# Conditioned attention with zero-padded queries and values, convolution on TensorE, expert tiles over more banks, one block

**Profiler page.** The page is one execution under the profiler, slowest core; times in us unless marked ns, Lnnn a source line. Parts: engine busy times, 40 slices in busy tenths (PEclk is TensorE's granted clock), DMA queues, the critical chain, the costliest instruction groups (busy, mean ns, idle before and its releaser), DMA issues.

```text
span 678.7 us, 11047 instructions
## 1 busy us (share of the span) xinstructions
PE 468.1 (69%) x3753; PEld 363.8 (54%) x3753; DVE 350.4 (52%) x827; ACT 269.8 (40%) x729; POOL 212.3 (31%) x212
## 2 busy tenths in 40 slices
PE   2778697875888882767676775758888478574622
PEld 2556475663777771546555664636667256351311
DVE  2187877646353534520001005783754668988853
ACT  0324344422465641214443544213676355323322
POOL 1425435145142315460004004644122522434100
PEclk9999798985899995659988999776999768865555
DMA  9630000001153441025567663001555100000000
GB/s 320 181 105 2 0 2 1 1 1 41 53 156 91 138 125 47 24 87 170 167 182 194 194 176 92 12 27 29 157 160 153 35 10 1 4 1 0 5 4 8
DMA packets 79014, 53.58 MB, mean 79 GB/s; under 512 B 14608, under 2 KB 72912, under 8 KB 78704
## 3 DMA queue, kind: packets, MB, share of 16 engines
q1 hardware_dynamic: 76432, 48.37, 24.8%
q0 software_dynamic: 2048, 4.20, 2.1%
q10 hardware_dynamic: 480, 0.32, 0.2%
HBM read 44.34 MB, written 8.52 MB: 78 GB/s over the span
## 4 chain that ended last, share of the span: by engine, by line
PE 34%; DVE 23%; issue 10%; ACT 9%; POOL 4%; SPq 2%; another core or an unknown queue 2%; DMA 1%; POOLq 0%; DVEq 0%; ACTq 0%
PE PS L749 6%; PE PS L739 4%; DVE cond_ptbd L1164 4%; PE PS L1277 4%; PE PS L723 3%; PE PS L1245 2%; ACT hid L820 2%; DVE arena L1570 2%; PE PS L735 2%; PE PS L1523 2%; DVE arena L1736 1%; PE PS L1065 1%; PE PS L1268 1%; ACT arena L1693 1%
## 5 line engine op out<-in xcount | busy, mean ns | idle before, releaser
L1019 POOL TENSOR_TENSOR cond_kbd<-cond_qkv,const 128x2048 f32<-128x2048 f32 x16 | 59.6, 3724 | 19.4 <-ACT cond_qkv L1106 13.7
L749 PE MATMUL PS<-expert_w,hid 128*128 128x128 f32 x360 | 56.0, 294 | 13.1 <-ACT hid L820 10.5
L749 PEld LDWEIGHTS PS<-expert_w,hid 128*128 128x128 f32 x360 | 46.9, 199 | 22.3 <-issue 20.3
L820 ACT ACTIVATE hid<-PS,expert_b 128x128 f32<-128x128 f32 x120 | 37.5, 365 | 45.3 <-PE PS L739 28.2
L665 POOL DMA_INDIRECT picked<-slots_y,place_u x32 | 31.3, 977 | 74.7 <-DMA slots_y<-slot_y 65.9
L1164 DVE STREAM_TRANSPOSE cond_ptbd<-cond_sm 32x512 f32<-32x512 f32 x64 | 45.0, 703 | 2.4 <-PE PS L1077 1.2
L723 PE MATMUL PS<-slot_xT,expert_w 128*128 128x128 f32 x240 | 40.1, 292 | 7.5 <-issue 6.2
L812 ACT ACTIVATE hid<-PS,expert_b 128x128 f32<-128x128 f32 x120 | 37.6, 367 | 16.3 <-PE PS L723 14.8
L970 DVE SCALAR_TENSOR_TENSOR acc<-picked,weight,acc 128x128 f32<-128x128 f32 x8 | 2.8, 350 | 76.9 <-issue 70.3
L739 PE MATMUL PS<-hid,expert_w 128*128 128x128 f32 x240 | 36.1, 297 | 8.8 <-ACT hid L812 4.3
L1077 PE MATMUL PS<-cond_ptbd,cond_vbd 128*32 128x128 f32 x512 | 22.6, 332 | 24.0 <-DVE cond_ptbd L1164 24.0
(11 more groups left out here) (278 smaller groups left out, 1080.4 us busy)
## 6 DMA issues: line engine op xcount, KB each, us to landing
expert_w<-in_moe_w_dram SPq DMA_DIRECT2D x90, 256.0 KB
expert_w<-in_moe_w_dram SPq DMA_DIRECT2D x60, 128.0 KB
slot_x<-slots_x SPq DMA_DIRECT2D x60, 64.0 KB
slots_y<-slot_y SPq DMA_DIRECT2D x60, 64.0 KB
slots_x<-zeros SPq DMA_DIRECT2D x2, 960.0 KB, 6.4
rot_qk<-in_attn_qk_dram SPq DMA_DIRECT2D x1, 1024.0 KB, 8.2
arena<-in_attn_qk_dram SPq DMA_DIRECT2D x1, 1024.0 KB, 8.8
expert_b<-in_moe_b_dram SPq DMA_DIRECT2D x60, 2.0 KB
```

Of the source, the lines that this page charges most:

```text
L749: mm = nc.tensor.matmul(full(MO_[job], 2 * P, 3 * P), hid[:, i % 2, c, :], W[i % WB][:, lo + E * (c - first):lo + E * (c - first) + E], st ...
L820: ins = nc.scalar.activation(hid[:, i % 2, 2 + c, :], full(MB_[job_of(i)[0]], P * c, P * c + P), ACT.Relu, bias=WBIAS[i % WB][:, 2 + c:3 + c])
L1019: nc.gpsimd.tensor_tensor(ckbd[:], cqkv[s][:, P:2 * P].unsqueeze(1).to_broadcast([P, CH, P]), k["headmask"].unsqueeze(2).to_broadcast([P, ...
```

**Timings so far.**

| | before |
|---|---|
| profiled execution, time / span | 680.54 us / 678.7 us |
| PE busy | 468.1 us (69%), 3753 matmul instructions |
| DVE busy | 350.4 us (52%) |
| ACT busy | 269.8 us (40%) |
| POOL busy | 212.3 us (31%) |
| mean granted TensorE clock | 0.825 |
| chain that ended last, by engine | PE 34%, DVE 23%, issue 10%, ACT 9%, POOL 4% |
| PE / DVE busy, 300 to 340 us | 29.40 us / 0.00 us, clock 0.90 |
| PE / DVE busy, 580 to 620 us | 25.63 us / 34.02 us, clock 0.69 |
| PE / DVE busy, 620 to 650 us | 16.45 us / 25.79 us, clock 0.50 |
| PE / DVE busy, 650 to 679 us | 7.42 us / 11.68 us, clock 0.50 |

**Task.**

```python
x = x + rotary_attn(cond_attn(x, mask, cond))                  # 16 heads of 64 in the rotary one
x = x + experts0(quaternion_rotation(x, cond))                 # 8 experts, 2 of them per token, hidden 512
x = x + log_attn(experts1(x, cond))                            # experts 128 -> 256 -> 256 -> 128, then 8 heads of 128
x = x + bit_ffn(cond_attn2(x, mask, cond))

def cond_attn(x):                                              # 16 heads of 8
    q, k, v = heads(x @ Wq.T), heads(x @ Wk.T), heads(x @ Wv.T)
    attn = softmax(where(mask, -inf, q @ k.T / sqrt(8)))
    out = merge(attn @ v) @ Wo.T
    xn = out / rms(out) * rms_scale
    shift, sc = split(silu(cond) @ Wc.T + bc)
    return xn * (1 + sc) + shift

def bit_ffn(x):                                                # act_quant: 8 bits a row; weight_quant: -1, 0, 1
    h = act_quant(x) @ weight_quant(w1).T                      # 128 -> 512
    h = silu(depthwise_conv1d(h, conv_w, conv_b))              # 3 taps over the 32 positions, zero padding
    return act_quant(h) @ weight_quant(w2).T                   # 512 -> 128
```

**Change tried.** Cond attention: the keys are spread into 4 copies and no longer 16, the values into one copy a sequence; the queries are copied into a zero-padded tile of their own, in four ScalarE copies of 32 rows; scores are sixteen matmuls of 128 columns where they were four of 512; the probabilities are turned in one VectorE instruction over 128 rows where there were four over 32; the output projection is four matmuls where it was one. These tiles now have two buffers. Bit FFN: the quantised x is turned and shifted by one matmul against three shift matrices, a matmul of one row adds the bias, and three fp32 matmuls of 512 columns with weights multiplied by the taps give the convolution's result with tokens on the partitions; silu is a tanh on ScalarE and one multiplication on VectorE; the steps that transposed, scaled, padded and added taps are gone. Expert tiles use banks 0 to 7 by two tables, and in jobs 1 and 2 the second half of the relus runs on VectorE. The level masks of log attention are applied to fewer columns. The first block's steps are steps of the main block, ordered with the others; the small loads go ahead of the large weight loads. TIMES has new planned times for every step, so the order of all engines changes.

```diff
-        MA_, MB_, MO_ = (1,) * 4, (7,) * 4, (7,) * 4
+        MT_, MA_ = ((1, 1), (2, 3), (2, 2), (1, 1)), ((1, 1), (0, 1), (0, 1), (1, 1))
+        MB_, MO_ = ((7, 7), (7, 4), (7, 7), (7, 7)), ((7, 7), (6, 5), (6, 6), (7, 7))
...
+        RELU_S = [i for i in range(JOBS * SLOTS) if i // SLOTS in (0, 3)]
+        RELU_V = [i for i in range(JOBS * SLOTS) if i // SLOTS in (1, 2)]
...
-        with nc.Block() as block:
-            @block.sync
-            def _(sp):
-
-                sp.dma_start(const[:], d["const"]).then_inc(loaded["const"], 16)
...
+        def first_loads(sp):
+            sp.dma_start(xres[:], d["x"].rearrange("(n p) e -> p n e", p=P)).then_inc(loaded["x"], 16)
+            sp.dma_start(const[:], d["const"]).then_inc(loaded["const"], 16)
+            sp.dma_start(cond_w[0][:], d["cond_w0"]).then_inc(loaded["cond_w0"], 16)
+
+            sp.wait_ge(loaded["small"], 16 * 4)
+            sp.dma_start(wqk_in, d["attn0_qk"]).then_inc(loaded["attn"], 16)
...
+            def relu_v(m):
+                i = RELU_V[m]
+                dve.wait_ge(m_b_ps, i + 1)
+                if i >= 2:
+                    dve.wait_ge(m_out_ps, i - 1)
+                for c in range(2):
+                    ins = nc.vector.tensor_scalar(hid[:, i % 2, 2 + c, :], full(bank_of(MB_, i), P * c, P * c + P), WBIAS[i % WB][:, 2 + c:3 + c], 0.0, ALU.add, ALU.max)
+                ins.then_inc(m_bv_ready, 1)
...
+                nc.gpsimd.tensor_tensor(cwo[layer][:], cond_w[layer][:, 3 * E:4 * E].unsqueeze(1).to_broadcast([P, HG, E]),
+                                        k["ofgroup"].unsqueeze(2).to_broadcast([P, HG, E]), ALU.mult).then_inc(c_wo_ready, 1)
...
             def spread_keys(n):
 
                 s = n % CS
                 pool.wait_ge(c_qkv_ready, base + n + 1)
-                if base + n:
-                    pool.wait_ge(c_scores_ps, base + n)
-                nc.gpsimd.tensor_tensor(ckbd[:], cqkv[s][:, P:2 * P].unsqueeze(1).to_broadcast([P, CH, P]),
-                                        k["headmask"].unsqueeze(2).to_broadcast([P, CH, P]), ALU.mult).then_inc(c_kbd_ready, 1)
+                if base + n >= CS:
+                    pool.wait_ge(c_oT_ps, base + n - CS + 1)
+                nc.gpsimd.tensor_tensor(ckx[s][:], ckv[s][:, 0:P].unsqueeze(1).to_broadcast([P, HG, P]),
...
             def spread_values(n):
 
                 s = n % CS
                 pool.wait_ge(c_qkv_ready, base + n + 1)
-                nc.gpsimd.tensor_tensor(cvbd[s][:], cqkv[s][:, 2 * P:3 * P].rearrange("p (h c) -> p h c", c=CD).unsqueeze(2).to_broadcast([P, CH, 4, CD]),
-                                        k["ownquarter"].rearrange("p (h j) -> p h j", j=4).unsqueeze(3).to_broadcast([P, CH, 4, CD]), ALU.mult).then_inc(c_vbd_ready, 1)
+                if base + n >= CS:
+                    pool.wait_ge(c_oT_ps, base + n - CS + 1)
+                nc.gpsimd.tensor_tensor(cvx[s][:], ckv[s][:, P:2 * P].unsqueeze(1).to_broadcast([P, SEQ, P]),
...
             def scores(n):
 
-                s = n % CS
-                pe.wait_ge(c_kbd_ready, base + n + 1)
+                s, bank = n % CS, COND_BANKS[layer][n]
+                pe.wait_ge(c_q_ready, base + n + 1)
+                pe.wait_ge(c_kx_ready, base + n + 1)
+                for g in range(4):
+                    for b in range(SEQ):
+                        mm = nc.tensor.matmul(full(bank, P * g, P * g + P)[S * b:S * b + S, :], cqx[s][:, g, S * b:S * b + S], ckx[s][:, :, S * b:S * b + S], start=True, stop=True)
+                mm.then_inc(c_scores_ps, 1)
+
+            def times_values(n):
+
+                s, bank = n % CS, COND_BANKS[layer][n]
+                pe.wait_ge(c_probsT_ready, base + n + 1)
+                pe.wait_ge(c_vx_ready, base + n + 1)
                 for b in range(SEQ):
-                    mm = nc.tensor.matmul(full(COND_BANKS[layer][n])[S * b:S * b + S, :], cqkv[s][:, S * b:S * b + S],
-                                          ckbd[:, :, S * b:S * b + S], start=True, stop=True)
-                mm.then_inc(c_scores_ps, 1)
-
-            def times_values(n):
-
-                s = n % CS
-                pe.wait_ge(c_probsT_ready, base + n + 1)
-                pe.wait_ge(c_vbd_ready, base + n + 1)
-                for m in range(4):
                     for g in range(4):
-                        h = 4 * g + m
-                        mm = nc.tensor.matmul(full(COND_BANKS[layer][n], P, 2 * P)[S * g:S * g + S, :], cvbd[s][:, h].rearrange("p j c -> p (j c)"),
-                                              cptbd[:, h, :], start=(m == 0), stop=(m == 3))
+                        mm = nc.tensor.matmul(full(bank, P * b, P * b + P)[S * g:S * g + S, :], cvx[s][:, b, S * g:S * g + S], cpT[s][:, 4 * g:4 * g + 4, :], start=True, stop=True)
                 mm.then_inc(c_oT_ps, 1)
 
             def project_o(n):
                 s = n % CS
+                if n == 0:
+                    pe.wait_ge(c_wo_ready, layer + 1)
+                    pe.wait_ge(own_ready, 1)
+                    pe.wait_ge(mod_rows, 4)
                 pe.wait_ge(c_oT_ready, base + n + 1)
                 nc.tensor.matmul(full(COND_BANKS[layer][n], 0, 2 * P), own_seq[:, SEQ * n:SEQ * n + SEQ, :].rearrange("b q t -> b (q t)"),
                                  modT[:, layer].rearrange("b m e -> b (m e)"), start=True, stop=True)
-                nc.tensor.matmul(full(COND_BANKS[layer][n], 2 * P, 3 * P), coT[s][:], w[:, 3 * E:4 * E], start=True, stop=True).then_inc(c_z_ps, 1)
+                for h in range(HG):
+                    mm = nc.tensor.matmul(full(COND_BANKS[layer][n], 2 * P, 3 * P), coT[s][:, h].rearrange("p b t -> p (b t)"), cwo[layer][:, h, :],
+                                          start=(h == 0), stop=(h == HG - 1))
+                mm.then_inc(c_z_ps, 1)
...
+                nc.scalar.activation(ckv[s][:], full(bank, 2 * P, 4 * P), ACT.Copy).then_inc(c_qkv_ready, 1)
+                for g in range(4):
+                    r = slice(S * g, S * g + S)
+                    ins = nc.scalar.activation(cqx[s][r, g, :], full(bank, P, 2 * P)[r], ACT.Copy)
+                ins.then_inc(c_q_ready, 1)
...
-                if base + n:
-                    dve.wait_ge(c_oT_ps, base + n)
-                for b in range(SEQ):
-                    last = nc.vector.transpose(cptbd[S * b:S * b + S, :, S * b:S * b + S], csm[s][S * b:S * b + S, :, :])
-                last.then_inc(c_probsT_ready, 1)
+                if base + n >= CS:
+                    dve.wait_ge(c_oT_ps, base + n - CS + 1)
+                nc.vector.transpose(cpT[s][:], csm[s][:]).then_inc(c_probsT_ready, 1)
...
-                    nc.vector.copy_predicated(lamw, levelmask[:, l, :].unsqueeze(1).to_broadcast([P, LH, S]),
-                                              z[:, n, LH * (l + 1):LH * (l + 2)].unsqueeze(2).to_broadcast([P, LH, S])).then_inc(dve_step, 1)
+
+                    near = S - (1 << l >> 1)
+                    nc.vector.copy_predicated(lamw[:, :, 0:near], levelmask[:, l, 0:near].unsqueeze(1).to_broadcast([P, LH, near]),
+                                              z[:, n, LH * (l + 1):LH * (l + 2)].unsqueeze(2).to_broadcast([P, LH, near])).then_inc(dve_step, 1)
                     dve.wait_ge(dve_step, own.next())
...
+            def spread_taps(tap):
+
+                if tap == 0:
+                    pool.wait_ge(folding, 8)
+                else:
+                    pool.wait_ge(taps_done, 3 * tap)
+                nc.gpsimd.tensor_tensor(tz[tap % 2].rearrange("p (c f) -> p c f", f=P), k["ident"].unsqueeze(1).to_broadcast([P, NF, P]),
+                                        conv[:, :, tap:tap + 1].to_broadcast([P, NF, P]), ALU.mult).then_inc(taps_done, 1)
...
         def ffn_tensor(pe):
-            def transpose_xq(n):
-                pe.wait_ge(xq_ready, n + 1)
-                claim(pe, (FB,), (o_ready, n + 1))
-                nc.tensor.transpose(full(FB, P, P + P // 2).bitcast(BF16), xq[:], ident_b[:]).then_inc(xqT_ps, 1)
-
-            def spread_scale(n):
-                pe.wait_ge(diag_ready, n + 1)
-                pe.wait_ge(xqT_ready, n + 1)
-                nc.tensor.matmul(full(FB, 3 * P // 2, 5 * P // 2), k["ones"], dg, start=True, stop=True).then_inc(sbc_ps, 1)
+            def taps_of_all(tap):
+                pe.wait_ge(taps_done, 3 * tap + 1)
+                claim(pe, (TB,), (taps_done, 3 * tap + 3))
+                nc.tensor.matmul(full(TB), k["ones"], tz[tap % 2], start=True, stop=True).then_inc(taps_done, 1)
+
+            def transpose_x(n):
+                pe.wait_ge(xd_ready, n + 1)
+                claim(pe, (FX[n],), (turned_ready, n + 1))
+
+                nc.tensor.matmul(full(FX[n], 0, 3 * P), xd, taps_id, start=True, stop=True).then_inc(turned_ps, 1)
+
+            def bias(n):
+                if n == 0:
+                    pe.wait_ge(taps_done, 12)
+                pe.wait_ge(turned_ready if FH[n] == FX[n] else xd_ready, n + 1)
```

(133 more changed lines are left out.)

692 lines of the change are left out of this document (385 added, 307 removed), and 83 rows, old and new, of the table TIMES.

**Forecast.** No one engine bounds the kernel; chains of short steps between engines do. Terms 15 + 30 + 8 + 17 = 70 us off 680.5 to 689 give 611 to 619 us; predicted 613 us, 8 in 10 between 590 and 642.

**Effect.** Faster: a run takes 9.5% less time than it did.

The changed kernel takes 624.05 us, the median of 4 runs (622.58 to 632.33), where the kernel before took 687.81 us in the same session: ratio 0.9054, interval 0.8974 to 0.9134. The profiled execution spans 621.8 us; PE is busy 481.7 us of it (77%, before 69%), DVE 300.3 us (before 350.4), ACT 246.9, POOL 169.9 (before 212.3), and the mean granted clock is 0.876 (before 0.825). TensorE is busy 13.6 us longer in a span 56.9 us shorter.

A forecast was written before the change was run, and what follows sets the result against it.

The forecast's parts named there:

- The start, priced at 15 us: Kernel start: steps merged, small loads first; first attention tile near 7 us, about 15 us gained.
- Cond attention, priced at 30 us: Cond attention's spread and turn: 3.6 us less in each of 16 tiles, about half on the chain; 30 us.
- Experts, priced at 8 us: Expert tiles: TensorE waits 10.5 us for the second relu; more banks and relus on VectorE return about 8 us.
- Bit FFN, priced at 17 us: Tail: one tile's chain stays near 14 us, three taps 5.2 us, but two buffers overlap neighbours; 17 us gained.
- The way to the other side, 700 us: Bias and taps add 6.9 us per tile on the chain, first block and attention hidden; slower by over 2%: 0.02.

**Why the total was right and most of its terms were not.**

**The main cause is the new order of the steps, and its early part pays only with the shorter attention.** With the preparation in its own block, the kernel took 637.1 us in the new order and 670.6 us in the old one, on the same instructions, banks and loads: 33.6 us of the 64. The forecast of 613 us, 590 to 642, held the measured 624.05, but its sum of four terms (start, attention, experts, FFN) had none for the order. That the four add up to 70 us near the measured 64 is partly luck: they leave out the largest step, the term for the experts was not found, and the new FFN brought nothing when it was added in the old order. Steps of the ratio, from the kernels that were measured one on top of the other (a point is 1% of the kernel before):

| added | ratio to the kernel before | step |
|---|---|---|
| new attention | 0.9733 | -2.7 points |
| new bit FFN | 0.9763 | +0.3, within the intervals |
| early loads, banks, relus, level masks | 0.9713 | -0.5, within the intervals |
| new order of all steps | 0.9254 | -4.6 points |
| one block | 0.9054 | -2.0 points |

The steps depend on the sequence in which they are added: the new attention is worth about 20 us in the old order, but 36 us in the kernel before with the new order up to the end of the first expert job (695.3 to 659.0 us). One more reserve: the old order had no places for the new FFN steps, which were given places near the old ones. The half of the order's worth that lies ahead of the first routing is free of that: put back there alone, with the FFN untouched, the old order cost 17.6 us. For the other 16 us the cause is measured only as "order, FFN's places included". The new banks are part of what that order rests on: the routing of log attention's gates uses bank 2 while expert tiles run, where it was tied to bank 7. The later new order was tried neither on the old banks nor on the old attention.

**Why the early order needs the shorter attention.** In the kernel before, TensorE waited only 1.8 us for the attention's spread of the keys and turn of the probabilities ahead of the first routing (149.1 us): in its order TensorE folds weights between the first tiles' steps, from 30.3 to 41.9 us, and the spread and the turn run beside that. So shorter steps gained little there, 2.6 us at the first routing. The new early order lets the first tiles' scores follow their projections at once. With the old attention TensorE then waited 8.4 us for the spread and 11.4 us for the turn, and the first routing came at 155.9 us; with the new attention in the same order it waited 1.2 and 4.3 us, and the first routing came at 138.3 us. These waits are 14.3 of the 17.6 us between the two.

A smaller part is GpSimd against VectorE: with attention's old 3.61 us spread of the keys, a 0.69 us subtraction or product of VectorE lasted up to 3.98 us. In the first 240 us the stretches of these two steps add up to 2.3 us in the kernel before, to 5.7 us with the new early order, and to 0.5 us with the new attention in that order. The Trainium skill's "GPSIMD Engine Reference" (section 8, Key points) says that GpSimd shares its SBUF interfaces with VectorE and contends with instructions of two SBUF inputs; the stretched instruction has two such inputs, and the trace agrees.

**TensorE's rate differs between the traces, and that is not shown to be the order's doing.** With the old order ahead of the first routing and the new one behind it, four matmuls took 2.04 us where the same four took 1.13 us in the new order, and up to the first routing PE was busy 112.6 us for 1138 instructions against 97.6 us for 1134: 15.1 us, beside 19.7 us of delay. But the kernel before with the new attention and the new early order ran 1134 instructions too, behind the first block in the same order as the faster one, at the slower rate until 50 us and busy 107.7 us. Its first routing was still 8.2 us earlier than with the new attention in the old order (138.3 us for 146.5). So the order gains without the rate, and how much of the 17.6 us is the rate is open. The "TensorE: Matmul & The Clock Gate" page of the Trainium skill (Part 1) says that an array that is not kept busy runs at 1.2 GHz and at 2.4 GHz when it is. The rows agree with two rates, one about half of the other, but not with gaps as the cause here: in the slower trace TensorE worked from 38.22 to 44.50 us without a pause and stayed at the slower rate, while in the faster one it worked from 21.95 to 24.88 us without a pause and its next matmuls, at 25.28 us, ran at the faster rate (32 instructions in 1.08 us, which take 1.93 us in the slower trace). The clock column does not show it: it reads 1.00 in 20 to 60 us of the slower trace and 0.96 in that of the faster.

**The start, priced at 15 us: about right.** The small loads land at 8.48 us and not 11.43, the first attention matmul starts at 7.28 us and not 23.35, and the merged block alone is worth 13.0 us by the medians (637.1 to 624.05) and 8.8 us by the traces. The earlier loads were worth little by themselves: together with banks, relus and masks 3 us in the old order, within the intervals.

**Cond attention, priced at 30 us: the right size only in an order that it does not name.** The price per tile was near (3.6 to 1.04 us on GpSimd, 2.8 to 0.71 on VectorE, about 1.1 us of small copies given back). But it was taken as a gain in half of the 16 tiles whatever the order. In the old order the new attention moved the first routing from 149.1 to 146.5 us only, and the whole kernel by 18.4 to 20 us, by the traces all behind the last expert tile. With the new early order it moved the first routing by 17.6 us and the whole kernel by 36 us.

**Experts, priced at 8 us for more banks and for half of the relus on VectorE: not found.** The stores of the 30 expert tiles of jobs 1 and 2 span 106.5 us before and 104.1 us after. With the relus back on ScalarE the kernel took 628.7 us, in runs that overlap with 624.05, so up to some 5 us of the 8 may be theirs. What the banks are worth was not run alone. The likely reason is the weights: the wait for a relu was listed as the last releaser, but DMA engines are 66% busy in that stretch in both, and the chain after has waits for loads of 4.39, 3.35 and 2.25 us. That the loads set the pace is argued from the chain; a kernel with smaller loads was not run.

**Bit FFN, priced at 17 us in the tail: the tail came, the net did not.** From the last log norm to the end it is 72.6 us before and 51.6 us after, and the last two outputs moved from 13.9 to 2.5 us apart. The three tap matmuls take 2.8 us in the tail and not the 5.2 us taken from the 1.2 GHz row; the mean granted clock is 0.79 there where 0.50 stood. But added to the new attention in the old order the new FFN left 673.7 us for 671.1: the 11 us of its tail were given back ahead of it. Whether it is worth having under the new order is not shown, as no kernel had the new order with the old FFN.

**The way to the other side, 700 us, was half seen.** Its mechanism was bias and tap matmuls on the chain at 1.2 GHz, 6.9 us a tile. In the changed kernel they stand on the chain of the tail, but at 3.9 us a tile. With the new FFN alone in the kernel before they took 6.0 to 6.4 us in three tiles of the tail, and that kernel was slower, 698.3 us; yet its tail was 7.7 us shorter, and the loss lay ahead of it. The early order alone cost time too, 695.3 us. The two parts that cost time by themselves are in the kernel that is 9.5% faster.

**What to carry to other kernels.**

Where each engine runs a fixed list over many overlapping stages, shorter instructions and the order of the list are one change: measure a part in the list that was made for it, and redo the list when a step gets shorter. To see whether an order and a set of instructions need each other, run all four combinations. Look at the length of the same matmul in both traces, not only at waits, and before crediting a difference in rate to the change, look for a trace with the same list at the other rate. Before crediting a wait to the engine it names, ask which load is right behind it.

**What the runs showed that was not expected.**

- A two-input VectorE instruction of 128x512 took 3.98 us beside a GpSimd instruction of 3.61 us, 0.69 us without. A cost of the old spread of keys was thus on VectorE as well, and no line of VectorE names it. In the kernel before it was small: two instructions of 2.82 us and one of 0.82, 4.4 us in all over the usual 0.69.
- With the old order ahead of the first routing, the granted-clock column read 1.00 in 20 to 60 us while four matmuls of 64x128 by 128 (eight instructions) took 2.04 us; the same four took 1.13 us in the new order. In the kernel before they also took 2.04 us, from 30 to 42 us, with the column at 1.00 in 20 to 40 us.
- Up to the first routing, 1134 instructions kept TensorE busy 97.6 us in one kernel and 107.7 us in another that executes the same attention and the same order of steps behind its first block.
- With the tap matmuls (0.93 us for each of 512 columns in the tail of the changed kernel) the mean granted clock of the tail rose, from 0.50 to 0.68 with the new FFN alone in the kernel before and to 0.79 in the changed kernel; TensorE was busy 43.8 of 64.9 us and 37.8 of 51.6 us, where it was 31.2 of 72.6. That the busier tail raised the clock is not separated by a run.
